# Edge attributes held twice on the partitions, their two products on the upper and lower rows of TensorE's array

**Profile.** How to read it: one execution, slowest core, us unless ns; L and a number is a source line. 1 busy time by engine, 2 the same in 40 slices (tenths; PEclk the granted TensorE clock), 3 DMA queues, 4 the chain that set the end, 5 groups by cost and what they waited for, 6 DMA issues and landing times.

```text
span 5869.4 us, 119386 instructions
## 1 busy us (share of the span) xinstructions
PE 4985.1 (85%) x30754; PEld 3923.1 (67%) x30754; DVE 3932.0 (67%) x15299; ACT 2762.6 (47%) x7059; POOL 3390.4 (58%) x3207
## 2 busy tenths in 40 slices
PE   0699999999588888879999999999977777566666
PEld 0467767776467777767777777777777777555555
DVE  1365666556389999985555555555557778788888
ACT  0355555555289999981111111111123333388887
POOL 0677777777555555543333333333257777677776
PEclk9999999999799999999999999999989999899999
DMA  9666666666356666654343433444357777666666
GB/s 324 174 145 141 146 144 143 144 146 144 64 172 193 193 190 193 192 186 123 117 119 116 120 117 118 119 117 120 109 177 247 241 242 249 203 186 188 187 188 177
DMA packets 608213, 970.66 MB, mean 165 GB/s; under 512 B 157339, under 2 KB 260885, under 8 KB 607295
## 3 DMA queue, kind: packets, MB, share of 16 engines
q1 hardware_dynamic: 461156, 711.08, 38.4%
q0 software_dynamic: 145792, 206.63, 17.2%
q10 hardware_dynamic: 1147, 51.78, 2.6%
HBM read 683.58 MB, written 336.72 MB: 174 GB/s over the span
## 4 chain that ended last, share of the span: by engine, by line
PE 54%; DVE 15%; issue 12%; POOL 8%; DMA 6%; SPq 3%; ACT 2%; DVEq 1%; POOLq 0%; ACTq 0%
PE bank L1863 12%; PE bank L1868 12%; POOL rows L772 8%; PE bank_pair L1765 5%; PE bank L1774 3%; PE bank L1772 3%; PE bank_pair L1953 3%; DMA rows<-z,wgidx 3%; PE bank L1803 3%; PE bank L1773 3%; PE bank_pair L1792 3%; SPq L516 2%; DVE nstats L963 2%; DVE nt L1321 2%; DVE stats L963 2%
## 5 line engine op out<-in xcount | busy, mean ns | idle before, releaser
L772 POOL DMA_INDIRECT rows<-x,wgidx x1176 | 1131.1, 962 | 631.5 <-ACT xn L1453 303.0
L772 POOL DMA_INDIRECT rows<-h,wgidx x588 | 555.4, 944 | 1077.8 <-DVE wgidx L1277 916.7
L1561 ACT ACTIVATE nhid<-bank,gb 128x512 f32<-128x512 f32 x392 | 269.4, 687 | 1381.9 <-PE bank L1868 1381.9
L1290 DVE TENSOR_SCALAR eq<-node_no,win_key 128x352 fp32r<-128x352 f32 (+2 forms) x2352 | 757.8, 378 | 22.4 <-PE bank_pair L1934 19.2
L1934 PE MATMUL bank_pair<-rows,eq 128*128 128x128 f32 x4704 | 592.8, 287 | 207.5 <-DMA rows<-z,wgidx 122.5
L772 POOL DMA_INDIRECT rows<-z,wgidx x588 | 609.9, 1037 | 239.2 <-issue 162.4
L1863 PE MATMUL bank<-gw,nhid 128*128 128x128 f32 x6272 | 736.2, 276 | 1.8 <-issue 1.8
L1934 PEld LDWEIGHTS bank_pair<-rows,eq 128*128 128x128 f32 x4704 | 565.8, 200 | 234.6 <-issue 234.3
L1863 PEld LDWEIGHTS bank<-gw,nhid 128*128 128x128 f32 x6272 | 716.0, 192 | 3.4 <-issue 3.4
L1868 PE MATMUL bank<-nT,gw 128*128 128x512 f32 x1568 | 707.1, 594 | 0.0
L741 POOL DMA_INDIRECT rows<-in_x_dram,gidx x392 | 396.7, 1012 | 279.4 <-DVE gidx L1038 160.3
(11 more groups left out here) (205 smaller groups left out, 10704.2 us busy)
## 6 DMA issues: line engine op xcount, KB each, us to landing
na<-x SPq DMA_DIRECT2D x392, 256.0 KB
x<-nt SPq DMA_DIRECT2D x196, 256.0 KB
h<-no SPq DMA_DIRECT2D x196, 256.0 KB
na<-h SPq DMA_DIRECT2D x196, 256.0 KB
nb<-dinv_rows SPq DMA_DIRECT2D x196, 256.0 KB
z<-no SPq DMA_DIRECT2D x196, 256.0 KB
na<-z SPq DMA_DIRECT2D x196, 256.0 KB
nb<-x SPq DMA_DIRECT2D x196, 256.0 KB
```

The source lines that it names most:

```text
L772: pool.indirect_dma_start(rows4(t)[:, s, :], None, of, bass.IndirectOffsetOnAxis(ap=wgidx[:, t.slot(4), s:s + 1], axis=0))\
L1290: ins = V.tensor_scalar(reached(eq[:, t.slot(), s, :], s).bitcast(F32R), reached(node_no[:, :], s), win(win_key, t)[:, s:s + 1], None, ALU ...
L1561: S.activation(nhid[:, c, :], bank[1 + c][:, :], ACT.Relu, bias=gb1[:, c:c + 1]).then_inc(ghid_act, 1)
```

**Starting point.**

- the profiled execution's own time: 5871.11 us
- its span: 5869.4 us
- first and last product L1774: 219.8 and 1541.8 us
- last pair of adds into `x1`: ends at about 1603 us
- busy, 600 to 800 us: PE 200.00, POOL 155.13, DVE 121.69, ACT 103.32 us of 200
- turned rows, starts in one turn: L1701 (eight) 809.43, L1782 (four) 810.36, then L1792 at 810.72 us
- gathers L741 and adds L751: eight a turn on POOL
- packets under 512 B, whole kernel: 157,339 of 608,213

**Reference program.**

```python
def _L0_gnn_ref(x, edge_index, edge_attr, W1, b1, W2, b2):
    row = edge_index[0]
    col = edge_index[1]
    msg = jnp.concatenate([x[row], x[col], edge_attr], axis=-1)   # 128 + 128 + 64
    h = jax.nn.relu(msg @ W1 + b1)                                # 320 -> 256
    msg_out = h @ W2 + b2                                         # 256 -> 128
    return jax.ops.segment_sum(msg_out, row, num_segments=x.shape[0])

h = jnp.maximum(_layernorm(x, axis=-1), 0.0)
x = x + _L0_gnn_ref(h, edge_index, edge_attr_64, ...)
```

**Patch.** The attributes of each edge are loaded twice into 128 columns, so that one transpose puts a copy on partitions 0 to 63 and another on 64 to 127. The 64 rows of W1 for the attributes are loaded as two blocks: those for the first 128 hidden units on partitions 0 to 63, those for the second on 64 to 127. The two attribute products of a turn then stand one after the other at the end, on different rows of the array and into different banks.

```diff
-        w1e = sb("w1e", [64, 256])
+        w1e = sb("w1e", [128, 128])
-        eav = sb("eav", [128, 2, 4, 64])
+        eav = sb("eav", [128, 2, 4, 2, 64])
-        eT = sb("eT", [64, 512])
+        eT = sb("eT", [128, 512])
...
-                to = eav[:, t.slot(), :, :]
-                if last_turn(t):
...
-                    sp.dma_start(to, of.rearrange("(s p f) -> p s f", p=128, f=64)).then_inc(ea_loaded[t.slot()], 16)
+                to = eav[:, t.slot(), :, :, :]
+                for c in range(2):
+                    if last_turn(t):
...
+                        sp.dma_start(to[:, :, c, :], of.rearrange("(s p f) -> p s f", p=128, f=64)).then_inc(ea_loaded[t.slot()], 16)
...
-                        p = 64 if j == 2 else 128
-                        S.activation(to[:, :], of[0:p, :], func).then_inc(turned_out, 1)
+                        S.activation(to[:, :], of[:, :], func).then_inc(turned_out, 1)
...
+            def hidden_of_edges():
+
+                for c in range(2):
+                    f = slice(128 * c, 128 * c + 128)
+                    T.matmul(bank[3 + c][:, :], w1s[:, f], hTs[:, :], start=True, stop=False)
+                    T.matmul(bank[3 + c][:, :], w1d[:, f], hTd[:, :], start=False, stop=False)
+
+                for c in range(2):
+                    of = slice(64 * c, 64 * c + 64)
+                    T.matmul(bank[3 + c][:, :], w1e[of, :], eT[of, :], start=False, stop=True).then_inc(hid_psum, 1)
...
-                    for c in range(2):
-                        f = slice(128 * c, 128 * c + 128)
-                        T.matmul(bank[3 + c][:, :], w1s[:, f], hTs[:, :], start=True, stop=False)
-                        T.matmul(bank[3 + c][:, :], w1d[:, f], hTd[:, :], start=False, stop=False)
-                        T.matmul(bank[3 + c][:, :], w1e[:, f], eT[:, :], start=False, stop=True).then_inc(hid_psum, 1)
+                    hidden_of_edges()
...
-                        ins = T.transpose(bank[2][0:64, 128 * s:128 * s + 128], eav[:, t2.slot(), s, :], ident[:, :])
+                        ins = T.transpose(bank[2][:, 128 * s:128 * s + 128], eav[:, t2.slot(), s, :, :].rearrange("p c f -> p (c f)"), ident[:, :])
```

More of the change, by code:

```diff
@@ L406, in build @@
         rest = E - (EDGE_TURNS - 1) * 512
-        n_const = 19
+        n_const = 20
         def nodes(a, n, count=512):
@@ L509, in _ @@
             load_list(sp, list_i[:, 1, :], dst, 0)
-            consts = [(w1s[:, :], m1_w1[0:128, :]), (w1d[:, :], m1_w1[128:256, :]), (w1e[:, :], m1_w1[256:320, :]),
+            consts = [(w1s[:, :], m1_w1[0:128, :]), (w1d[:, :], m1_w1[128:256, :]), (w1e[0:64, :], m1_w1[256:320, 0:128]), (w1e[64:128, :], m1_w1[256:320, 128:256]),
                       (w2c[:, :, :], m1_w2.rearrange("(c p) n -> p c n", p=128)), (l1w[:, :], l1_w), (gw1[:, :], g_w1),
@@ L548, in load_attributes @@
                 wait_past(sp, turned, 3 * (t.n - 1))
-                to = eav[:, t.slot(), :, :]
-                if last_turn(t):
[L551 to L556, removed]
-                    sp.dma_start(to, of.rearrange("(s p f) -> p s f", p=128, f=64)).then_inc(ea_loaded[t.slot()], 16)
+                to = eav[:, t.slot(), :, :, :]
+                for c in range(2):
+                    if last_turn(t):
+                        flat = ea_flat[t.n * 512 * 64:E * 64]
+                        whole = rest // 128
+                        sp.dma_start(to[:, 0:whole, c, :], flat[0:whole * 128 * 64].rearrange("(s p f) -> p s f", p=128, f=64)).then_inc(ea_loaded[t.slot()], 16)
+                        sp.dma_start(to[0:rest % 128, whole, c, :], flat[whole * 128 * 64:].rearrange("(p f) -> p f", f=64)).then_inc(ea_loaded[t.slot()], 16)
+                    else:
+                        of = ea_flat[bass.ds(t.n * (512 * 64), 512 * 64)]
+                        sp.dma_start(to[:, :, c, :], of.rearrange("(s p f) -> p s f", p=128, f=64)).then_inc(ea_loaded[t.slot()], 16)
             def load_near(t):
@@ L1726, in mlp_step @@
                     wait_past(pe, hid_out, 2 * t2.n)
-                    for c in range(2):
-                        f = slice(128 * c, 128 * c + 128)
-                        T.matmul(bank[3 + c][:, :], w1s[:, f], hTs[:, :], start=True, stop=False)
-                        T.matmul(bank[3 + c][:, :], w1d[:, f], hTd[:, :], start=False, stop=False)
-                        T.matmul(bank[3 + c][:, :], w1e[:, f], eT[:, :], start=False, stop=True).then_inc(hid_psum, 1)
+                    hidden_of_edges()
                 if t1:
-                    pe.wait_ge(ea_loaded[t1.slot()], 16 * (t1.use() + (2 if last_turn(t1) else 1)))
+                    pe.wait_ge(ea_loaded[t1.slot()], 32 * (t1.use() + (2 if last_turn(t1) else 1)))
                     pe.wait_ge(mlp.xn_ready, t1.n + 1)
@@ L1738, in mlp_step @@
                     for s in range(4):
-                        ins = T.transpose(bank[2][0:64, 128 * s:128 * s + 128], eav[:, t1.slot(), s, :], ident[:, :])
+                        ins = T.transpose(bank[2][:, 128 * s:128 * s + 128], eav[:, t1.slot(), s, :, :].rearrange("p c f -> p (c f)"), ident[:, :])
                     ins.then_inc(turned, 1)
@@ L1769, in near_step @@
                     wait_past(pe, hid_out, 2 * t3.n)
[L1770 to L1774, removed]
+                    hidden_of_edges()
                 if t2:
-                    pe.wait_ge(ea_loaded[t2.slot()], 16 * (t2.use() + (2 if last_turn(t2) else 1)))
+                    pe.wait_ge(ea_loaded[t2.slot()], 32 * (t2.use() + (2 if last_turn(t2) else 1)))
                     pe.wait_ge(mlp.xn_ready, 2 * t2.n + 2)
```

**Predicted.** It took TensorE to set the first stage's pace at 13.68 us a turn, then GpSimd at 13.2: 0.48 us saved times 97 turns is 47 us, so 5872.9 - 47 = 5826 us, between 5790 and 5860.

**Outcome.** The edit cost 0.88% of the run time.

The changed kernel takes 5928.21 us (median of four runs, 5920.32 to 5929.10), the kernel before 5875.52 us beside it: a ratio of 1.0088, 95% interval 1.0076 to 1.0100, about 53 us slower. The profiled execution has a span of 5927.3 us against 5869.4 us. GpSimd's last gather of the first stage ends at 1557.2 us, before it was 1502.8 us: 54.4 us of the loss lie ahead of that point, and from the end of the last adds on both kernels take the same time to within 2 us.

The account below looks back on a forecast made before the run.

Parts of the forecast that it names:

- TensorE set the pace before: First layer's stage: TensorE bounds the kernel before, busy 200.00 of 200 us, a turn repeating every 13.68 us.
- The saving on TensorE: First stage, per turn: 0.3 + 0.43 - 0.1 us off, from 13.68 to about 13.05 us.
- the two attribute products overlap by half: TensorE, end of a turn: of the second attribute product's 0.86 us, 0.43 us hidden behind the first, an estimate.
- The one visit fewer to half rows: TensorE's turn: one visit to half rows instead of two, each change costing about 0.1, so about 0.3 us off.
- The wider transposes: TensorE's turn: wider attribute transposes add about 0.1 us; four narrow ones take 0.36, a wide one 0.116.
- GpSimd comes next: First stage: GpSimd sets the pace after TensorE, 10.6 us busy plus 2.4 of gaps, 13.0 us a turn before waits.
- I take 13.2 us for the stage's turn: First stage after the change: a turn of 13.2 us, 0.48 saved, times 97 turns, 47 us.
- the waits for landing: GpSimd's waits for adds to land, on top of 13.0 us a turn; about 1 us each where they occur.
- The way to a slower kernel: First stage: GpSimd's turn grows to 14.0 us and TensorE waits, 31 us more, 5904 us; slower had chance 0.07.
- The extra packets: Second attribute load, 128 KB in small packets a turn: in the slower case they hold back GpSimd's adds.

**Why the prediction was wrong.**

The main cause: with TensorE's turn cut from 13.68 to 12.44 us, GpSimd sets the pace of the first stage, and its turn is 14.32 us, longer than TensorE's was, because SyncE's near loads (1 MB a turn: the near stretch of `x` and the near numbers) now begin, in about half of the turns, within 3.5 us behind the start of a pair of its adds. That pair lands late, and the next one waits 2.13 us on average beyond the usual gap; where these loads stood ahead of a pair it was 0.65 us in the kernel before and 0.41 in the changed one. With the changed kernel slowed to 13.69 us a turn by idle products the time was that of before, 5873.7 us. With the stretch of `x` in these loads cut from 768 to 48 KB a turn, the changed kernel took 5877.2 us, 51 us less, and the kernel before 5868.7. The 8.5 us between these two, little more than the noise, are the part of the loss that the stretch of `x` does not explain. With the near numbers and the attributes cut as well, only the row of indices whole, the changed kernel took 5849.7 us, 0.44% less than the kernel before, with a turn of 13.47 us.

That these loads delay the adds by where they fall, and not by their bytes alone, is read from the traces, where both kernels load the same bytes; no run moved the loads alone.

- That TensorE set the pace before, in that stage, was right. It was busy for all of 200 us, and with the stretch of `x` in its loads cut to 48 KB the kernel before still took 5868.7 us, 0.1% less, at 13.69 us a turn.
- The saving on TensorE was put at 0.63 us a turn and measured 1.24. I had the two attribute products overlap by half, 0.43 us, since each is two instructions that follow each other on the same rows; the four took 1.06 us where one product took 1.05, so they overlap wholly, and the pair saves 1.04 us. The one visit fewer to half rows was put at 0.3, part of it in an attribute product; on the two full products beside a change of rows it gave 0.20 (0.86 for 0.95 and for 0.97). The wider transposes cost nothing where 0.1 was put: four take 819.77 - 819.42 = 0.35 us, as the narrow ones did (0.36). By the Trainium skill, "TensorEngine Tiling (Array Packing)", Key Properties, different tiles can run in parallel and changing the tiling mode drains the engine; the trace agrees with both, by the 1.06 us for two products and by the 0.95 for 0.86 us of the product ahead of a change.
- That GpSimd comes next, with 13.0 us of work and gaps, was right: 10.58 + 2.40 us.
- The failed step is "I take 13.2 us for the stage's turn": it priced the waits for landing at 0.2 us a turn, less than the half microsecond of the kernel before. They measured 1.21 us. It gave no reason for the 0.2, though it said that these waits depend on where the near loads fall: at the new pace the loads fell behind the start of a pair in half of the turns, where they had never fallen before.
- The way to a slower kernel was named with the right engine and a near price (14.0 us a turn, 5904 us; measured 14.32 and 5928), but with the wrong cause. The extra packets hold back nothing: the kernel before with two attribute loads a turn took 5873.9 us, and the changed kernel with one took 5935.4 us, no faster than with two.

Why the order is so steady at the old pace is not shown. In the kernel before GpSimd's waits come to just what is left of TensorE's turn, 13.68 us, while hardly any of them is for TensorE or an engine fed by it. That a GpSimd which runs early meets its loads later and waits longer would do this, but no run here isolates it. Nor was it tried to hold back the near loads until a pair has landed. The waits that stay with small near loads (0.58 us in the changed kernel) stand behind the pairs into which the 256 KB row of indices falls; why it delays them and the equally large row of near numbers does not is open too.

By the Trainium skill, "DMA: Bandwidth & Descriptors", Queues, rings and completion order, each DMA engine serves its queues in turn, packet by packet, and a completion signal lands only after the earlier writes of that engine, across queues. The trace fits it: for the pair with near loads behind it the changed kernel's chain of waits has 6.34 us from the start of the second add to its landing, and 3.24 us for a later pair with no load of SyncE within 7 us ahead of it. This does not tell sharing of bandwidth from ordering of the signal.

```profile
556.57 6.34 DMA x<-nt,sidx
...
1580.64 3.24 DMA x<-nt,sidx
```

**What to carry to other kernels.**

When the busiest engine gets faster, price the next engine with its waits, not only with its work and gaps: here GpSimd's 13.0 us of work were 14.32 us with waits, and the kernel lost 53 us by a TensorE that was 1.24 us a turn faster. Waits for a transfer to land depend on what else is in flight, and transfers are timed by the engines that free their buffers, so look in the trace at where each large load falls from the start of the transfers on the critical engine, and ask where it will fall at the new pace. A change can be judged at the old pace by padding the engine that it speeds up; equal time there and loss without the pad says that the pace is at fault.

**What the runs showed of the hardware.**

- Two float32 products of 64 rows each, on the upper and the lower rows and into different banks, took 1.06 us together, and one alone 1.05 us, although each is two instructions. In the turn shown, their first instructions start at 817.43 and 817.44 us and their second ones at 817.96 and 817.97.
- Where 1 MB of loads began 0.5 to 3.5 us behind the start of two 64 KB adding DMAs, GpSimd, which does two gathers in between, waited 2.13 us on average beyond its gap for their landing; where it began 2.7 to 0.5 us ahead, 0.65 us in the kernel before and 0.41 in the changed one. Where 304 KB began behind the start, it waited 0.01 us.
- In the changed kernel TensorE fell to its lower clock, 1.2 GHz, in such a stall: it was idle for 2.40 us before L1801 at 806.45, the granted clock was 0.50 from 807.00 to 810.40, and the sixteen products of L1805 took 3.42 us from start to next start (807.04 to 810.46) where they take 1.78 at 2.4 GHz (821.88 to 823.66). Between 400 and 1500 us the chain of work that ended last holds nothing of TensorE, so by the profile this set no time.

```profile
806.45 0.79 PE L1801 MATMUL bank<-bias_split,ones 128*128 128x512 f32 x1 [2.40 <-ACT ehid L1494]
807.04 3.62 PE L1805 MATMUL bank<-w2c,ehid 128*128 128x128 f32 x16
810.46 1.06 PE L1771 MATMUL bank_pair<-nb,xw 128*128 128x128 f32 x4
```

```profile
807.00:810.40 3.40, 3.40 (x17) 3.35 (x16) 2.68 (x15) 3.40 (x10) 2.79 (x3) 0.50 0.43 39
```
